# Cross attentions: query and output-projection blocks as whole runs of 12 matmuls on every second step

### Which function is being tuned?

```python
# layer 0 (L0_xcond), B=8, S=512, D=512, 16 heads, 77 context rows
q = (ada_ln(x) @ Wq + bq)                       # "query"
scores = einsum('bqhd,bkhd->bhqk', q, k) / sqrt(32)
attn = softmax(scores)
out = einsum('bhqk,bkhd->bqhd', attn, v)
x = x + (out @ Wp + bp)                         # "project"
# layer 1: self attention, then
qc = (ln(x) * (1 + sc_x) + sh_x) @ cq_W         # "query"
cross = attn(qc, kc, vc, cond_kv_mask) @ co_W   # "project"
x = x + g_x * cross
# then the MLP with 2048 hidden channels
```

### What was edited?

In steps 0 to 7 the two halves of a query block are both issued in the odd step; in steps 7 to 14 the two halves of a projection block are both issued in the second of their two steps, the even one (u is the step less 7). Nothing is changed in what is computed, in the operations, in the buffers or in the semaphores.

```diff
-                    if after and n < 2 * NG:
-                        query(b + 1, n // 2, n % 2)
+                    if after and n < 2 * NG and n % 2:
+                        query(b + 1, n // 2, 0)
+                        query(b + 1, n // 2, 1)
                     if rest == 0 and g >= 0:
                         attend(b, g, par)
                     elif rest == 0 and before:
...
-                    if before and 0 <= u < 2 * TT:
-                        project(b - 1, u // 2, u % 2, 1 - par)
+                    if before and 0 <= u < 2 * TT and u % 2:
+                        project(b - 1, u // 2, 0, 1 - par)
+                        project(b - 1, u // 2, 1, 1 - par)
```

### Where does the old version spend its time?

One profiled execution on the slowest core, in us unless ns is written; L12 is line 12 of the kernel. 1 busy time (PEld: TensorE's weight loads), 2 busy tenths in 40 slices (PEclk: granted clock), 3 DMA queues, 4 the chain that ended last, 5 costly groups with the idle time before them and its releaser, 6 DMA issues. The chain is left out here.

```text
span 2743.4 us, 45387 instructions
## 1 busy us (share of the span) xinstructions
PE 2523.7 (92%) x13712; PEld 1851.3 (67%) x13712; DVE 1556.1 (57%) x4076; ACT 1264.2 (46%) x2712; POOL 1000.4 (36%) x1233
## 2 busy tenths in 40 slices
PE   7689999769999999999997699999789999999997
PEld 4367676457776767767675456666468888888886
DVE  3268787466666666675665377776454334433442
ACT  1145554248787777877777344444232111111110
POOL 0024444335656566665765134344301001110111
PEclk9889999879999999999999899999889999999999
DMA  9511222143232332323322212212142011101100
GB/s 270 158 51 60 79 74 78 57 122 98 70 93 72 89 97 76 89 69 98 97 69 60 82 46 85 73 61 76 63 135 77 4 46 50 50 10 39 50 35 16
DMA packets 129477, 207.43 MB, mean 76 GB/s; under 512 B 39903, under 2 KB 40672, under 8 KB 129264
## 3 DMA queue, kind: packets, MB, share of 16 engines
q1 hardware_dynamic: 119023, 171.36, 21.8%
q0 software_dynamic: 10240, 33.56, 3.2%
HBM read 115.87 MB, written 38.65 MB: 56 GB/s over the span
## 5 line engine op out<-in xcount | busy, mean ns | idle before, releaser
L1370 DVE CUSTOM_DVE_ANT_0 s_scores<-s_ps_score,s_mask_add 128x512 f32<-128x512 f32 x512 | 334.4, 687 | 278.8 <-PE s_ps_score L1439 275.4
L1254 POOL TENSOR_SCALAR s_probs<-s_probs,s_inv 128x512 f32<-128x512 f32 x512 | 350.0, 697 | 311.6 <-DVE s_inv L1377 310.4
L1297 ACT ACTIVATE s_probs<-s_scores,s_low_score 128x512 f32<-128x512 f32 x512 | 366.1, 717 | 83.8 <-DVE s_low_score L1370 64.8
L1619 ACT ACTIVATE m_hid<-m_ps_hid,m_b 128x512 f32<-128x512 f32 x128 | 88.3, 690 | 573.5 <-PE m_ps_hid L104 536.1
L1306 ACT COPY s_probs_t<-s_ps_turn 128x512 f32<-128x512 f32 x512 | 271.8, 581 | 141.7 <-PE s_ps_turn L1449 141.7
L795 POOL TENSOR_TENSOR x_probs<-x_probs,x_inv 128x308 f32<-128x308 f32 x256 | 195.5, 767 | 351.3 <-DVE x_inv L902 349.6
L1449 PE MATMUL s_ps_turn<-ident,s_probs 128*128 128x128 f32 x2048 | 276.6, 279 | 37.4 <-ACT s_probs_t L1306 37.4
L1449 PEld LDWEIGHTS s_ps_turn<-ident,s_probs 128*128 128x128 f32 x2048 | 236.9, 143 | 109.7 <-issue 58.6
L847 ACT ACTIVATE x_probs<-x_scores 128x308 f32<-128x308 f32 x256 | 118.1, 461 | 354.1 <-DVE x_scores L912 352.9
L1647 DVE CAST m_hh<-m_hid 128x512 fp32r<-128x512 f32 x128 | 54.3, 424 | 372.6 <-ACT m_hid L1619 372.6
L1591 POOL TENSOR_TENSOR m_res<-m_res,m_gated 128x512 f32<-128x512 f32 x32 | 41.5, 1296 | 485.9 <-DVE m_gated L1660 485.4
(11 more groups left out here) (164 smaller groups left out, 5357.9 us busy)
## 6 DMA issues: line engine op xcount, KB each, us to landing
s_stack<-s_high_part SPq DMA_DIRECT2D x512, 64.0 KB, 2.0
x_after_cross<-x_res POOLq DMA_DIRECT2D x64, 256.0 KB, 2.3
norm_x<-x_after_cross SPq DMA_DIRECT2D x16, 1024.0 KB, 8.1
s_stack<-s_with_cos SPq DMA_DIRECT2D x256, 64.0 KB, 2.0
p_w<-L_xcond_adaLN_W SPq DMA_DIRECT2D x9, 1024.0 KB, 14.9
norm_x<-x SPq DMA_DIRECT2D x8, 1024.0 KB, 5.2
x_res<-x SPq DMA_DIRECT2D x8, 1024.0 KB, 5.3
s_res<-x_after_cross SPq DMA_DIRECT2D x8, 1024.0 KB, 6.8
```

Source lines behind the costliest of these rows:

```text
L1254: pool.tensor_scalar(tile, tile, inv[:, n % PR:n % PR + 1], 0.0, ALU.mult, ALU.add).then_inc(probs_done.sem, 1)
L1297: act.activation(probs[:, n % PR, :], scores[:, n % 2, :], ACT.Exp, bias=low_score[:, n % PR:n % PR + 1], scale=-1.0, accum_out=sums[:, n ...
L1370: dve.tensor_tensor_reduce(scores[:, n % 2, :], score_ps[n % 2][:, :], mask_add[:, 2 * half + n % 2, :], 1.0, BIG, ALU.add, ALU.min, low_s ...
```

### What were the times without the change?

| | |
|---|---|
| time, median of 3 | 2737.27 us (2728.56 to 2740.75) |
| span of the profiled execution | 2743.4 us |
| TensorE busy over the span | 2523.7 us (92%) |
| VectorE, ScalarE, GpSimd busy | 1556.1, 1264.2, 1000.4 us |
| 300 to 450 us (layer 0's cross attention, steady): TensorE busy | 149.35 of 150 us, granted clock 1.00 |
| the same stretch: VectorE, ScalarE, GpSimd busy | 118.38, 80.85, 67.19 us |
| 400 to 450 us: TensorE busy | 49.94 of 50 us, granted clock 1.00 |
| 1650 to 1850 us (layer 1's, steady): TensorE busy | 200.00 of 200 us, granted clock 1.00 |
| 300 to 450 us: waits of TensorE for another engine in the table of waits | 0.6 us, for the gated tile |

### Did it help?

Change in run time: +0.47%.

The changed kernel took 2746.58 us (median, 2739.3 to 2752.31), the kernel before 2730.66 us when the two were run side by side. The ratio is 1.0047 with a 95% interval of 1.0034 to 1.0060: slower, by about half of what was forecast.

A forecast was written before the change was run, and what follows sets the result against it. TensorE was taken to set the time (busy 49.94 of 50 us); added waits of 2.1 us a batch, over some six and a half steady batches in each of two layers, made 27 us: 2763 us, 8 times in 10 between 2742 and 2785.

The forecast's parts named there:

- Whole runs save nothing: TensorE's stream where the change acts: two steps took 4.68 us, a bare step and a full one 4.67.
- 2.1 us a batch: Cross attention: added waits at steps 14, 10 and 0 to 1, less the gated tile's wait, total 2.1 us.
- The attend of step 14 waits 1.0 us, steps 0 and 1 0.95, step 10 0.4: TensorE in a batch: waits for step 13's copy about 1.0 us, step 15's about 0.95, in step 10 about 0.4.
- The wait for the gated tile: Step 13: a wait of 0.25 us that the change removes, set against the added waits.
- over some six and a half steady batches in each of two layers: Both layers' cross attentions: 2.1 us a batch over these batches makes 27 us.
- The rival named in the prediction: VectorE and ScalarE drain their queues, copies land in time, only gated waits go (14 x 0.25 us): 2734 us; no separate chance.

### Why the prediction came out too high

The prediction was 2763 us: whole runs of 12 matmuls save nothing, and the steps left without dense work (bare steps) open waits of 2.1 us a batch in both cross attentions, 27 us in all. The kernel became slower, by 16 us between the medians and 0.47% (0.34 to 0.60) by the ratio.

- **Main cause of the outcome.** In steps without dense work TensorE now comes to an attend, a turn, a score or a transpose before the tile that it needs has gone through VectorE and ScalarE. In layer 0's cross attention a batch in the loop (batches 1 to 4; the others are written out) grew from 44.56 to 47.84 us at the same granted clock, of which 3.83 us are waits that were not there and 0.54 us one that went. With the change made in layer 0 alone the kernel was as much slower (ratio 1.0047) as with the change in both layers.
- **"Whole runs save nothing": right.** The distances between starts were kept: score to turn 0.52 us, turn to score 0.43, turn to the first matmul of a run 0.36, that one to the next 0.31, inside a run 0.23. Where no wait stood, a pair of steps with a query block took 4.69 us before (2.34 + 2.35) and 4.66 after (0.95 + 3.71). The Trainium skill (Perfetto Trace Analysis, Matmul Optimizations) says that the matmul engine scales its power with its utilization, so that matmuls should come back-to-back in batches. In this case the stream was already without gaps and the granted clock stood at 1.00 in these stretches before and after, so the longer run had next to nothing to give.
- **"The attend of step 14 waits 1.0 us, steps 0 and 1 0.95, step 10 0.4": right for a batch behind the loop, where the rows were read.** That batch showed 1.01, 0.98 and 0.46 us. The chain is score, maximum, subtraction, exponential, copy, and ScalarE's copy stood behind the exponential of its step though the turn that it copies was done: the turn of step 13 started at 426.41 and lasted 0.60 us, its copy began only at 428.28, right behind an exponential that began at 427.92. The Trainium skill (TensorE: Matmul & The Clock Gate, Architectural detail: the array is 16× 32×32, not 1× 128×128) calls the queues of ScalarE and VectorE strict FIFO. This trace agrees: ScalarE stood idle for 0.32 us ahead of that exponential, waiting for VectorE, while the turn behind it in the queue was done at 427.01.
- **"2.1 us a batch": too small for the loop.** The batch behind the loop grew by 2.3 us, but the four looped ones by 3.3. In them the chain ends later (the attend of step 14 starts 3.34 us after score 13, not 3.01), and two waits had been overlooked: 0.48 us at the attend of step 6, which lost the query half ahead of it, and 0.33 us at the transposes for the batch after next in step 8. The wait for the gated tile, which goes, was taken as 0.25 us and was 0.54 in the loop. Reading one batch and pricing all with it was the mistake.
- **The step that failed: "over some six and a half steady batches in each of two layers".** Layer 1's looped batch went from 50.22 to 50.31 us. There each score is followed by a mask matmul, which makes a bare step 1.33 us long and not 0.95. From score 13 to the attend of step 14 TensorE now has 2.77 us of work of its own in place of 2.0, and the tile needs about 3.0, so only some 0.26 us of waiting is left. The rows used for the sum were all of layer 0. With the mask matmul taken out of layer 1 on both sides, the change cost 28.8 us (1.1%), and the looped batch there grew from 44.56 to 47.9 us. So the mechanism was right and one of the two layers didn't meet its condition. That this kernel's 28.8 us lie so close to the forecast's 27 is in part luck: 2.1 us a batch was too small, and a gain in the first batch was not counted.
- **Not counted: the first batch.** From layer 0's first score to the attend of step 2 in batch 1 it took 50.2 to 51.1 us in the three traces with query halves and 45.5 to 47.3 in the five with whole query runs, some 4 us less. That offsets much of what these runs cost later, when a looped batch takes 46.02 us in place of 44.56: with only the query blocks made whole runs the ratio to before was 1.0010 (0.9996 to 1.0024), with only the projection blocks 1.0045 (1.0027 to 1.0064). The granted clock of 150 to 200 us was 0.86 in the three traces with query halves and 0.90 to 0.97 in those with whole runs. For the changed kernel's 0.93 that is worth 50 x 0.07 = 3.5 us at most, and for 0.90, the lowest, 2 us at most; in that trace the stretch was still 3.0 us shorter than the shortest with halves, so the clock is not all of it. Besides, the query half in step 0 stood 2.9 us in front of score 1 waiting for VectorE to make its operand, where now scores 0 and 1 both go ahead of that wait. What each of the two gives was not tried.
- **The rival named in the prediction**, that drained queues would let the copies land in time, did not happen: in layer 0 the attend of step 14 was ready 0.9 to 1.3 us ahead of its tile in each of batches 1 to 6.

The sum, an estimate from the traces at full clock: the seven distances from batch to batch behind that start in layer 0 grew by about 4 x 3.3 + 2.3 + 2.7 + 1.4 = 19.6 us, less about 4 us at its start, and layer 1 stayed within what one trace can tell; 15.6 us, against 16 us between the medians and 13 by the ratio. The span from the first to the last score of layer 0 grew by 13.6 us in the traces themselves, in which the granted clock was 0.97 before and 0.99 after over 150 to 510 us.

### What carries over to other kernels?

On an engine that is busy all the time, as TensorE was here, moving work between steps saved nothing by itself; what it moved is the time that other engines have between a producer and its consumer. Before evening out or bunching work, write down for each consumer on the full engine how long its chain takes (here 3.0 to 3.3 us) and how much of the engine's own work will still lie between (here, at the attend of step 14, 2.0 or 2.77 us). The wait followed that difference (1.0 to 1.3 us in layer 0, 0.26 in layer 1), and 0.39 us a step decided between a loss of 3.3 us a batch and one of 0.1. Do that sum for each stage and for looped and unrolled batches apart, as the same code has other slack in each.

### What did the runs show of the hardware that was not expected?

- A mask matmul with one row of weights in bf16 and 308 columns costs a step 0.39 us in a stream without gaps, although its own distance to the turn behind it is only 0.23 us: the score ahead of it holds on for 0.61 us instead of 0.52, and the turn behind it leads to its successor after 0.50 instead of 0.43. Without it a looped batch of layer 1 took 44.56 us in place of 50.22, 5.66 us less; 16 x 0.39 would be 6.24, and the gated tile's wait of 0.54 us, which comes back, is nearly all the rest.
- The granted clock at the start of layer 0's cross attention followed the order of the dense work: 0.86 with query halves (three traces), 0.90 to 0.97 with whole runs (five), in a stretch in which TensorE was busy for 41 to 42 of 50 us either way.
- Moving one wait can wake another behind it: with the attend moved to the end of its step the transposes for the batch after next waited 1.1 us for ScalarE, more than the 0.7 us that the attend had waited, and step 10 grew by 0.57 us.
- Where layer 0's loop begins its second pass, at batch 3, VectorE stood still for 3.6 to 4.3 us in each of the eight traces, at an instruction for which the profile shows nothing that it waited for; TensorE then waited 1.4 to 3.0 us at a score, 2.9 in the kernel before and 1.7 in the changed one. Layer 1's loop has no such stop. Its cause was not looked for. The row of the kernel before:
```profile
292.88 0.48 DVE L910 TENSOR_REDUCE x_mx<-x_ps_score 128x4 f32<-128x308 f32 x1 [4.01 <-issue]
```
